# Host layout of x by tile, paired first loads, part of the first sums on another engine, and the last product of the last unit pair in banks of its own

### Which function is being tuned?

```python
def _L0_attn_ref(x, wq, wk, wv, wo, q_norm_w, k_norm_w):
    q = _rmsnorm((x @ wq.T).reshape(B, L, 16, 64), q_norm_w)
    k = _rmsnorm((x @ wk.T).reshape(B, L, 4, 64), k_norm_w)
    v = (x @ wv.T).reshape(B, L, 4, 64)
    ...
    attn = jnp.einsum('bqhd,bkhd->bhqk', q, k) * scale + bias[None]
    attn = jax.nn.softmax(jnp.where(masked[None], -jnp.inf, ...), axis=-1)
    out = jnp.einsum('bhqk,bkhd->bqhd', attn, v).reshape(B, L, 1024)
    return out @ wo.T

def _L0_ffn_ref(x, W_r, W_k, W_v, mu_r, mu_k):
    x_prev = jnp.concatenate([jnp.zeros((B, 1, C), x.dtype), x[:, :-1, :]], axis=1)
    xr = mu_r * x + (1.0 - mu_r) * x_prev
    xk = mu_k * x + (1.0 - mu_k) * x_prev
    r = jax.nn.sigmoid(jnp.einsum('btc,dc->btd', xr, W_r))
    k_act = jnp.square(jax.nn.relu(jnp.einsum('btc,dc->btd', xk, W_k)))
    return r * jnp.einsum('btc,dc->btd', k_act, W_v)

xn = _layernorm(x, axis=-1)          # x: (4, 4096, 1024)
x = x + _L0_attn_ref(xn, ...) + _L0_ffn_ref(xn, ...)
```

### What does the change do?

The host stores x by tile, so that each partition's eight chunks of a tile lie side by side. The two parts of the first tile are loaded in four transfers of two chunks each instead of eight, and the constants' transfer stands behind the first part. The sums over chunks of the first part move to VectorE, those of the second part stay on GpSimd, each with two chunks in one operation. ScalarE does one small square ahead of the first wait. The first centring is split, so that its second half stands behind the first half's scaling. For the last unit of the last tile P3 comes before P4; P4 goes to two banks of its own, with no wait for `c22`, `c21` waits for `c22` instead of P4, and VectorE multiplies the two halves of P4 by the gate and adds them at the very end, with two stores of their own.

```diff
     nc = bass.Bass("TRN2", target_bir_lowering=False, dynamic_dma_scratch_size=1024)
-    xin = nc.dram_tensor("xin", [D, CORE_T + HALO], F32, kind="ExternalInput").ap()
+    xin = nc.dram_tensor("xin", [128, NCH * (CORE_T + HALO)], F32, kind="ExternalInput").ap()
     yout = nc.dram_tensor("yout", [D, CORE_T], F32, kind="ExternalOutput").ap()
...
     s_const, s_vec, s_init, s_x = sem("const"), sem("vec"), sem("init"), sem("x")
-    s_x0 = [[sem("x0h%dc%d" % (h, i)) for i in range(NCH)] for h in range(2)]
-    s_wa, s_sumx = sem("wa"), sem("sumx")
+    s_x0 = [[sem("x0h%dc%d" % (h, i)) for i in range(4)] for h in range(2)]
+    s_wa, s_sumx0, s_sumx1 = sem("wa"), sem("sumx0"), sem("sumx1")
     s_w = [sem("w0"), sem("w1"), sem("w2"), sem("w3")]
...
     s_kact, s_r = sem("kact"), sem("r")
-    s_xres, s_post, s_y = sem("xres"), sem("post"), sem("y")
+    s_xres, s_post, s_y, s_tail = sem("xres"), sem("post"), sem("y"), sem("tail")
 
...
 
-        xin3 = xin.rearrange("(c p) t -> p c t", p=128)
...
+        def x_piece(lo, n):
+            return xin[:, NCH * lo:NCH * lo + NCH * n].rearrange("p (c t) -> p c t", t=n)
...
+        def x_tile(tt):
+            return x_piece(HALO + TILE * tt, TILE)
...
         yout3 = yout.rearrange("(c p) t -> p c t", p=128)
...
         for h, (lo, n) in enumerate(PARTS):
-            for ci in range(NCH):
-                e.dma_start(out=xnc(ci, lo, n), in_=xin3[:, ci, lo:lo + n]).then_inc(s_x0[h][ci], 16)
-                if h == 0 and ci == 0:
-                    e.dma_start(out=vec[:, :], in_=c_vec[:, :]).then_inc(s_vec, 16)
+            for i in range(4):
+                e.dma_start(out=xn3[:, 2 * i:2 * i + 2, lo:lo + n],
+                            in_=x_piece(lo, n)[:, 2 * i:2 * i + 2, :]).then_inc(s_x0[h][i], 16)
+            if h == 0:
+                e.dma_start(out=vec[:, :], in_=c_vec[:, :]).then_inc(s_vec, 16)
         for n in range(2):
...
             u = NU * tt
-            cols = slice(TILE * tt, TILE * tt + TILE)
             e.wait_ge(s_p3, u + KQ + 1)
...
                 e.wait_ge(s_halo, tt + 1)
-                e.dma_start(out=xn3[:, :, HALO:TT],
-                            in_=xin3[:, :, HALO + TILE * (tt + 1):HALO + TILE * (tt + 2)]).then_inc(s_x, 16)
+                e.dma_start(out=xn3[:, :, HALO:TT], in_=x_tile(tt + 1)).then_inc(s_x, 16)
             e.wait_ge(s_p3, u + F1 + 1)
...
             load_w(tt, 17)
-            e.dma_start(out=xry3, in_=xin3[:, :, HALO + TILE * tt:HALO + TILE * (tt + 1)]).then_inc(s_xres, 16)
+            if tt == 0:
+                for (lo, n), skip in zip(PARTS, (HALO, 0)):
+                    e.dma_start(out=xry3[:, :, lo + skip - HALO:lo + n - HALO],
+                                in_=x_piece(lo, n)[:, :, skip:n]).then_inc(s_xres, 8 * 2)
+            else:
+                e.dma_start(out=xry3, in_=x_tile(tt)).then_inc(s_xres, 16)
             e.wait_ge(s_p3, u + O0 + 1)
...
                 st = slice(4 + 2 * w, 6 + 2 * w)
+                first = 256 if tt + 1 == NT and w == 1 else 0
                 e.wait_ge(s_post, 10 * tt + 5 + 3 * w)
-                e.dma_start(out=yout3[:, st, cols], in_=xry3[:, st, :]).then_inc(s_y, 16)
+                e.dma_start(out=yout3[:, st, TILE * tt + first:TILE * tt + TILE],
+                            in_=xry3[:, st, first:TILE]).then_inc(s_y, 16)
                 st = slice(2 * w, 2 * w + 2)
...
                                 in_=xry3[:, st, 256 * col:256 * col + 256]).then_inc(s_y, 16)
-        e.wait_ge(s_y, 96 * NT)
+        for i in range(2):
+            e.wait_ge(s_post, 10 * NT + i + 1)
+            e.dma_start(out=yout3[:, 6 + i, TILE * (NT - 1):TILE * (NT - 1) + 256],
+                        in_=xry3[:, 6 + i, 0:256]).then_inc(s_y, 16)
+        e.wait_ge(s_y, 96 * NT + 32)
 
...
 
+        def p4_last(tt, j):
+            e.wait_ge(s_mask, NSTEP * tt + NSTEP)
+            e.wait_ge(s_t, 4 * (5 * tt + PROD[j]) + 4)
+            t4 = tparts(tt, PROD[j])[3]
+            for i, pos in enumerate(LOADS[j]):
+                slot = wslots[(NLOAD * tt + pos) % 4]
+                for c in range(4):
+                    mm = e.matmul(psS[:, 512 * i:512 * i + 256],
+                                  slot[:, 512 * QA22 + 128 * c:512 * QA22 + 128 * c + 128], t4[:, c, :],
+                                  start=(c == 0), stop=(c == 3))
+                mm.then_inc(s_tail, 1)
...
         def p3(tt, j):
...
                          start=(ci == 0), stop=(ci == NCH - 1))
-            e.wait_ge(s_sumx, h + 1)
+            e.wait_ge((s_sumx0, s_sumx1)[h], 1)
             e.matmul(PART_PS[h][0], onesd[:, :], sumx[:, lo:lo + n], start=True, stop=True).then_inc(s_stat, 1)
...
                     front(tt + 1, KQ)
-                p4(tt, j)
-                p3(tt, j)
+                if tt + 1 < NT or j != W1:
+                    p4(tt, j)
+                    p3(tt, j)
+                else:
+                    p3(tt, j)
+                    p4_last(tt, j)
 
...
             if j == O0:
-                e.wait_ge(s_xres, 16 * (tt + 1))
+                e.wait_ge(s_xres, 16 * (tt + 2))
             e.drain()
...
         e.memset(ones32[:, :], 1.0).then_inc(s_init, 1)
+        (l0, n0), (l1, n1) = PARTS
+        acc = v3(ksq[:, 0:2 * n0], n0)
+        e.wait_ge(s_x0[0][0], 16)
+        e.wait_ge(s_x0[0][1], 16)
+        e.tensor_tensor(acc, xn3[:, 0:2, 0:n0], xn3[:, 2:4, 0:n0], op=ALU.add)
+        for i in range(2, 4):
+            e.wait_ge(s_x0[0][i], 16)
+            e.drain()
+            e.tensor_tensor(acc, acc, xn3[:, 2 * i:2 * i + 2, 0:n0], op=ALU.add)
+        e.drain()
+        e.tensor_tensor(sumx[:, 0:n0], acc[:, 0], acc[:, 1], op=ALU.add).then_inc(s_sumx0, 1)
         e.wait_ge(s_vec, 16)
-        (l0, n0), (l1, n1) = PARTS
         ln_variance(1, PART_PS[0][1], 0, n0)
         ln_centre(0, 4, PART_PS[0][0], 0, n0)
-        ln_centre(4, 8, PART_PS[0][0], 0, n0)
         ln_reciprocal(1, 0, n0)
...
         ln_variance(2, PART_PS[1][1], l1, TT)
+        ln_centre(4, 8, PART_PS[0][0], 0, n0)
+        e.drain()
         ln_scale(4, 8, 0, n0).then_inc(s_xn, 1)
...
 
+        for i in range(2):
+            st = 6 + i
+            e.wait_ge(s_tail, i + 1)
+            e.tensor_tensor(ct3[:, 2 + i, 0:256], psS[:, 512 * i:512 * i + 256], xkr3[:, st, 0:256], op=ALU.mult)
+            e.drain()
+            e.tensor_tensor(xry3[:, st, 0:256], xry3[:, st, 0:256], ct3[:, 2 + i, 0:256], op=ALU.add).then_inc(s_post, 1)
...
     def scalar_program(e):
...
             b = BANK["G2", tt, j][0]
-            e.wait_ge(s_p4, NU * tt + j + 1)
+            if tt + 1 == NT and j == W1:
...
+                e.wait_ge(s_c22, NU * tt + j + 1)
+            else:
+                e.wait_ge(s_p4, NU * tt + j + 1)
             for lo, hi, dst in quarter(j, 1, 0):
...
 
...
+        e.wait_ge(s_init, 1)
+        e.activation(qstd[:, 0:32], ones32[:, :], AF.Square)
         for h, (lo, n) in enumerate(PARTS):
             for ci in range(NCH):
-                e.wait_ge(s_x0[h][ci], 16)
+                e.wait_ge(s_x0[h][ci // 2], 16)
                 e.activation(sqparts[h][:, n * ci:n * ci + n], xnc(ci, lo, n), AF.Square).then_inc(s_xsq, 1)
-                if h == 1 and ci == 1:
+                if h == 1 and ci == 2:
                     ln_square(1, PART_PS[0][0], 0, PARTS[0][1])
...
 
-        for h, (lo, n) in enumerate(PARTS):
-            for ci in range(1, NCH):
-                if ci == 1:
-                    e.wait_ge(s_x0[h][0], 16)
-                e.wait_ge(s_x0[h][ci], 16)
-                e.drain()
-                op = e.tensor_tensor(sumx[:, lo:lo + n], xnc(0, lo, n) if ci == 1 else sumx[:, lo:lo + n],
-                                     xnc(ci, lo, n), op=ALU.add)
-            op.then_inc(s_sumx, 1)
+        lo, n = PARTS[1]
+        acc = v3(u2bufs[0], n)
+        e.wait_ge(s_x0[1][0], 16)
+        e.wait_ge(s_x0[1][1], 16)
+        e.tensor_tensor(acc, xn3[:, 0:2, lo:lo + n], xn3[:, 2:4, lo:lo + n], op=ALU.add)
+        for i in range(2, 4):
+            e.wait_ge(s_x0[1][i], 16)
+            e.drain()
+            e.tensor_tensor(acc, acc, xn3[:, 2 * i:2 * i + 2, lo:lo + n], op=ALU.add)
+        e.drain()
+        e.tensor_tensor(sumx[:, lo:lo + n], acc[:, 0], acc[:, 1], op=ALU.add).then_inc(s_sumx1, 1)
         e.wait_ge(s_wa, 32)
...
             xcore = xt[:, CORE_T - HALO: 2 * CORE_T]
+        x3 = xcore.reshape(NCH, 128, CORE_T + HALO).transpose(1, 0, 2)
+        cuts = [0, HALO + 256] + [HALO + TILE * t for t in range(1, NT + 1)]
+        xcore = np.concatenate([x3[:, :, a:b].reshape(128, -1) for a, b in zip(cuts[:-1], cuts[1:])], axis=1)
         vec = np.zeros((128, 32), dtype=np.float32)
```

### What did one profiled run look like?

The page is one execution under the profiler, slowest core; times in us unless marked ns, Lnnn a source line. Parts: engine busy times, 40 slices in busy tenths (PEclk is TensorE's granted clock), DMA queues, the critical chain, the costliest instruction groups (busy, mean ns, idle before and its releaser), DMA issues.

```text
span 1249.8 us, 15689 instructions; the slowest of 8 cores (1246.1 to 1249.8 us)
## 1 busy us (share of the span) xinstructions
PE 1232.3 (99%) x5738; PEld 997.3 (80%) x5738; DVE 695.6 (56%) x717; ACT 288.2 (23%) x436; POOL 493.3 (39%) x354
## 2 busy tenths in 40 slices
PE   7999999999999999999999999999999999999997
PEld 6887767888888777788888867688888876778886
DVE  5539566743535856654524767674534396565213
ACT  2120424311122133321112123332111202332110
POOL 6435033653343422363352523343454161334540
PEclk9899999999999999999999999999999999999999
DMA  8132132432543142241341204114333320113411
GB/s 242 44 92 68 50 109 79 117 119 69 142 128 101 35 129 73 68 136 68 116 154 68 102 34 135 68 69 142 127 101 101 121 82 7 62 68 113 157 68 68
DMA packets 29866, 119.68 MB, mean 96 GB/s; under 512 B 2528, under 2 KB 8928, under 8 KB 18784
## 3 DMA queue, kind: packets, MB, share of 16 engines
q1 hardware_dynamic: 29792, 118.68, 30.0%
HBM read 110.28 MB, written 8.39 MB: 95 GB/s over the span
## 4 chain that ended last, share of the span: by engine, by line
PE 94%; DVE 2%; DVEq 2%; issue 1%; POOL 0%; DMA 0%; ACT 0%; POOLq 0%; SPq 0%; ACTq 0%
PE psD L281 80%; PE psD L350 5%; PE psN L379 3%; PE psS L364 3%; PE psO L390 1%; PE psS L445 1%; PE psD L476 0%; PE psN L468 0%; POOL sumx L1104 0%; DVEq L571 0%; DVE xn L677 0%; DMA xn<-xin 0%; DVEq L581 0%; DVE tbuf L570 0%; DVE xn L669 0%
## 5 line engine op out<-in xcount | busy, mean ns | idle before, releaser
L281 PE MATMUL psD<-tbuf,wslot 128*128 128x256 f32 x2176 | 493.0, 382 | 2.5 <-DVE pbuf L558 1.1
L281 PEld LDWEIGHTS psD<-tbuf,wslot 128*128 128x128 f32 x2176 | 413.3, 191 | 74.8 <-issue 19.1
L1090 POOL TENSOR_TENSOR wslot<-wslot 128x512 f32<-128x512 f32 x84 | 117.3, 1397 | 689.7 <-DMA wslot<-w_all 689.7
L1092 POOL TENSOR_TENSOR wslot<-wslot 128x512 f32<-128x512 f32 x84 | 124.9, 1486 | 12.6 <-issue 0.9
L1096 POOL TENSOR_TENSOR wslot<-wslot 128x512 f32<-128x512 f32 x84 | 121.1, 1442 | 11.9
L1094 POOL TENSOR_TENSOR wslot<-wslot 128x512 f32<-128x512 f32 x84 | 124.3, 1480 | 0.0
L281 PE MATMUL psD<-xkr,wslot 128*128 128x256 f32 x512 | 116.0, 382 | 0.0
L281 PE MATMUL psD<-xry,wslot 128*128 128x256 f32 x512 | 115.3, 381 | 0.0
L281 PEld LDWEIGHTS psD<-xkr,wslot 128*128 128x128 f32 x512 | 96.0, 190 | 24.2 <-issue 11.8
L281 PE MATMUL psD<-qbuf,wslot 128*128 128x256 f32 x512 | 113.8, 379 | 0.0
L281 PE MATMUL psD<-kact,wslot 128*128 128x256 f32 x512 | 113.8, 379 | 0.0
(11 more groups left out here) (149 smaller groups left out, 1030.8 us busy)
## 6 DMA issues: line engine op xcount, KB each, us to landing
wslot<-w_all SPq DMA_DIRECT2D x86, 1024.0 KB, 7.5
xry<-xin SPq DMA_DIRECT2D x4, 2048.0 KB, 16.6
xn<-xin SPq DMA_DIRECT2D x3, 2048.0 KB, 17.4
yout<-xry SPq DMA_DIRECT2D x8, 512.0 KB, 11.3
yout<-xry SPq DMA_DIRECT2D x16, 256.0 KB, 10.2
wslot<-w_all SPq DMA_DIRECT2D x4, 512.0 KB, 8.0
xn<-xin SPq DMA_DIRECT2D x8, 136.0 KB, 3.9
xn<-xin SPq DMA_DIRECT2D x8, 128.0 KB, 6.0
```

Source lines behind the costliest of these rows:

```text
L281: mm = e.matmul(ps[:, 256 * i:256 * i + 256], slot[:, 512 * quad + 128 * c:512 * quad + 128 * c + 128], rhs[:, c, :], start=(first and i = ...
L1090: e.tensor_tensor(s1, a21, a22, op=ALU.add)
L1092: e.tensor_tensor(s2, s1, a11, op=ALU.subtract).then_inc(s_s12, 1)
```

### What were the times without the change?

| What | Before |
|---|---|
| time, median of 3 runs | 1250.38 us |
| the profiled execution's own time, and its span on the slowest core | 1251.3 us, 1249.8 us |
| spans of the 8 cores | 1246.1 to 1249.8 us |
| granted TensorE clock, by core | 0.996 to 0.998 |
| busy: TensorE, VectorE, GpSimd, ScalarE | 1232.3, 695.6, 493.3, 288.2 us |
| chain that ended last, by engine | PE 94%, DVE 2%, DVEq 2%, issue 1% |

### Faster or slower?

New time over old: 1.0189, so slower.

| What | Before | After |
|---|---|---|
| time, median | 1250.38 us | 1273.59 us (1272.72 to 1274.06) |
| ratio after to before, 95% interval | | 1.0189 (1.0145 to 1.0233) |
| profiled execution, span of the slowest core | 1249.8 us | 1272.5 us |
| spans of the 8 cores | 1246.1 to 1249.8 us | 1243.3 to 1272.5 us |
| VectorE, GpSimd, ScalarE busy | 695.6, 493.3, 288.2 us | 707.3, 493.6, 288.4 us |

What follows compares the result with a forecast made beforehand. The prediction took TensorE as the bound between the first P5 and last P3. From 1250.4 us it took 1.6 at the start and 2.3 at the end: 1246.4 us, 1242.8 to 1249.2 in 8 of 10 cases.

Steps and rivals of the forecast that it cites:

- the opening one: From first P5 to last P3 TensorE bounds, its work unchanged; only some 32 us before and 14 after can move.
- 2.8 us near the first P5: First 32 matmul records: some 2.8 us of slow TensorE; if the shorter start spares them, time near 1243.5 us.
- its widest bad case: Before P5: paired transfers land later, longer TensorE idle lengthens its slow stretch; start loses 4 us, giving 1252 us.
- The end: After last P3: VectorE's copy starts nearly 4 us earlier, less two added products and two additions; 2.3 us gained.
- The start: Before first P5: pair sums on VectorE bring the statistics earlier; 1.6 us gained, between 0.7 and 3.
- the mean would wait behind three squares: First statistics, ScalarE: mean's square queues behind three second-part chunks, holding statistics to about 12.3 us unless transfers land earlier.
- the sum: Whole kernel: 1250.4 less 1.6 at the beginning and 2.3 at the finish, about 1246.4 us.

### Why the prediction missed: two small gains as forecast, and a clock that it held fixed

**The main cause of the measured 1273.6 us is TensorE's granted clock.** In every execution of that measurement one to four pairs of neighbouring cores were struck, which here means a mean granted clock below 0.985 (it was 0.97). In the profiled one the clock of the struck cores stood at 0.81 for some 160 us near the start: such a core did 621 matmul records between 40 and 202 us where a spared one did 756, which is 29 us, and their spans were 1272.5 and 1243.3 us. The time is that of the slowest core, so one struck pair is enough.

**The step that failed** is the opening one: that TensorE's work between the ends stays as it is, so only the two ends can move. Its instructions stayed; their speed did not. The prediction knew slow TensorE only as 2.8 us near the first P5 (the first block product that needs both parts of the normalised tile), and its widest bad case, a longer slow stretch and late loads, was 1252 us.

**The end was sized rightly.** Forecast: 2.3 us, since VectorE's last work no longer waits for P4, the block product that now comes last, less four short operations. With the new end alone the spared cores took 1245.4 us against 1247.9 of the kernel before, so 2.5 us.

**The start was right in kind and somewhat too large.** Forecast: 1.6 us from earlier sums on VectorE. The statistics came 1.0 us earlier (12.52 us against 13.52), P5 1.0 us (31.2 against 32.2 in the mean of the cores), and the spared cores gain 1.2 us from the start on top of the end (1244.2 against 1245.4). The prediction feared that the mean would wait behind three squares of the second part, unless the transfers landed earlier. The wait did not come: those squares ended at 11.96 us and the mean was there at 11.91. The first part's transfers landed no earlier (9.72 us against 9.67), so the earlier sums are the work of VectorE; the second part's first chunk landed 0.7 us earlier (10.79 against 11.53), and that kept its squares out of the way. With the start alone the few spared cores (18) gained only 0.2 us. Part of that is the base: the spared cores of the kernel before that ran beside both took 1248.15 us, against which the end gains 2.75 us and the start 0.45. The rest stays unexplained.

**So the sum held where the clock held.** Forecast 3.9 us, measured 3.7 us on spared cores (1244.2 us against 1247.9). Run again, the changed kernel took 1246.99 to 1248.76 us in its four executions without a struck pair, against 1246.4 forecast, and the kernel before 1249.91 to 1253.59.

**Is the slow stretch the change's doing?** Only in part can this be answered. It is not made by the change alone: the kernel before had it in 20 of 41 executions, and its first measured median of 1250.38 us came from two executions that by their length were without it and one, 1276.4 us, that was as long as those with it; a fourth took 1452.2 us. Where one pair or more was struck for the usual time, the kernel before takes 1275 to 1277 us and the changed one 1270 to 1274. That the change makes the stretch more frequent is possible and not shown: 21 of 68 pairs were struck against 30 of 164, but 8 of those 21 are of the four executions that raised the question, and without them it is 13 of 52. The changed kernel's median was the longer one each time all the same, 1271.0 and 1271.6 us when it was run again beside 1251.6 and 1251.2.

The lowest count came when the first block product, P1, was held back by a wait: 4 of 56 pairs struck, medians of 1248.0 and 1249.1 us. That is not a matter of P1's time alone. P1 started at 18.2 us in the changed kernel, at 19.2 when held and at 19.7 in the kernel before, which had 18% of its pairs struck; and when P1 was moved back to 19.1 us by undoing the split of the centring, 6 of 32 were. My own first reason, the longer idle of TensorE ahead of P5 and its start from the half clock, fell: with the new start alone and with the changed kernel run again, the clock went from 1.00 to 0.81 at about 23 us, before that idle and with no half clock before it. What the wait changes (the loads beside it, the other engines, or how nearly the cores start together) was not tried, and why the clock falls on one pair and not on another stays open.

The Trainium skill, TensorE: Matmul & The Clock Gate, section "Seeing it yourself" in Part 1, tells of a peak-current limiter at 13/16 (0.81) that takes a whole die once a third core of it starts dense matmuls, and holds while the load lasts. The value agrees with this trace's 0.81. The extent and the length differ: here it struck cores by pairs, sometimes one pair alone, and in each of the three profiled executions with struck pairs it let go after some 160 us while TensorE stayed as busy. By the page's rule every execution would be as long as the few whose slow cores stayed at a mean clock of 0.81 to the end, near 1500 us; most ended near 1250 or 1274.

### What carries over to other kernels?

Before a change of a few us is judged by the slowest of eight cores, read span and granted clock core by core, and compare the cores that ran at full clock: here they say 3.7 us faster, while the medians say 23 us slower. A median of three executions is no base when the same kernel has two lengths 26 us apart and takes the longer one in about half of its executions. A forecast for such a kernel should carry the second length as a case with its own chance, taken from how often it shows in the times of before.

### What did the hardware show that was not expected?

The granted clock had a third value, 0.81, beside 1.0 and 0.5. It fell to it from full speed at two places. In one profiled execution of the changed kernel this was at 39 to 40 us, at the end of P5 and P6, which had begun at the half clock; in another, and in one of the kernel with the new start alone, it was at about 23 us, early in the second product, with no half clock before it. Both cores of a pair were struck for the same time (about 160.4 us on cores 0 and 1, 161.6 us on cores 4 and 5 of the first), and the clock came back to 1.0 while TensorE went on as before. Some executions took 1300 to 1470 us, with a mean clock of 0.95 to 0.83 on their slowest cores; no trace shows where it fell in them. In three it stayed nearly throughout: 1501.84 us with cores 0 and 1 at a mean clock of 0.81, 1500.88 us for the kernel before with its slowest cores at 0.82, and 1503.36 us for the kernel with the centring undone.
